# A recurrence on one Trainium2 core: the reciprocal of its caps moved behind the root, their clamp taken in the products

## The chip, the cores and the metric

The program runs on one core of a Trainium2 chip, as one launch. Its time is the device time in microseconds (us). The kernel before has a median of 1874.05 us over 3 runs (1873.61 to 1875.43). A profile is one further execution, recorded by the hardware profiler; its times are counted from the first instruction.

The engines are called TensorE (PE), the vector engine (DVE), ScalarE (ACT), GpSimd (POOL) and SyncE (SP), which here only issues DMAs. They run side by side and wait for each other by semaphores.

## What is computed

The reference is one layer of a perceiver: cross attention to a context, a gated delta rule over 32 tokens, and a mixture of 8 experts, each added to the input x of 32 x 32 x 512 elements. The change lies in the delta rule. For each of 32 sequences and 16 heads it carries two 64 x 64 matrices, `S_f` and `S_s`, which decay at different rates:

```python
def _cap(S):
    n = jnp.sqrt(jnp.sum(S * S, axis=(-2, -1), keepdims=True))
    return S / jnp.maximum(1.0, n / float(DK))

def step(carry, x):
    S_f, S_s = carry
    ...
    S_f = fdt[..., None, None] * S_f
    S_s = sdt[..., None, None] * S_s
    ...
    S_fc = _cap(S_f + rf * S_s)
    S_sc = _cap(S_s + rf * S_f)
    ot = fgt[..., None] * jnp.einsum('bhk,bhkv->bhv', qt, S_fc) + sgt[..., None] * jnp.einsum('bhk,bhkv->bhv', qt, S_sc)
    return ((S_fc, S_sc), ot)
```

The cap is the factor 1 / max(1, n / 64) by which a state is scaled down. It is multiplied with the decays (fd, sd) of the next token and with the output gates (fg, sg) of this one.

## The kernel before

The layer is a sequence of blocks with a barrier between any two of them: cross attention, the preparation of the delta rule, its recurrence, its outputs, then norm, routing and experts. The change is in the block `recurrence`, lines 974 to 1175, which the trace shows from about 806 to 1066 us.

The recurrence never forms the 64 x 64 matrices. The 512 pairs of sequence and head lie on 128 partitions, four to a partition (`SG` = 4), and a state is kept as coefficients over the tokens seen so far (`phi`, `psi`, up to 32 of them), with the products of keys (`G`) computed beforehand. Norms and products with the next key are quadratic and linear forms of those coefficients. `S_f` and `S_s` stand side by side, so a pair of caps is a tile of 2 x 4 values in each partition, 128x8 in the trace.

The loop runs over the tokens t = 0 to 31. In each step DVE does this, in the order in which the lines stand:

- L1126 to L1142: from the dots of the step before it makes the terms of the norms (`z`, `zz`), sums them (`n2`) and writes the squared norms, cut off at 0 from below, into `nm`. Between these instructions stand the `products` (L1112), which multiply `G` with the weights `pr` of the next key in blocks of 8 rows.
- ScalarE takes the root of `nm` into `root` (L1064) and signals `root_ready`.
- L1148: `sums(0)`, the sum over the first block of products (L1119). The number of blocks grows with t: one for t = 0 to 6, two for t = 7 to 14, three for t = 15 to 22, four for t = 23 to 30. In the last step, t = 31, there are no products and no sums.
- L1150: the root is raised to at least 1 (the clamp). L1151: `sums(1)`. L1153: the reciprocal, which writes `cap` and signals `psi_ready` to POOL.
- L1156: `sums(2)`. L1158: the caps times the next decays into `sc`. L1159: `sums(3)`.
- L1161 to L1172, then L1088, L1089 and L1093: the new `phi`, the dots, `psi` and the next `z` and `pr`, nearly all of them instructions with two tiles as inputs. A `sums` of a block that isn't there issues nothing.

DVE runs its instructions in order. Where one needs the result of an earlier one there is a wait on a semaphore (`need`), which ends when the earlier one has finished; otherwise the next instruction starts while the one before is still being finished.

POOL follows behind. For each t it waits for `psi_ready` and makes the step's output coefficients in four instructions that wait for one another: caps times gates (L1037), times `psi` (L1040), the sum of both (L1043), times a column of `G` (L1045). They count up `out_done`. The tiles `psi` and `cap` are rings of 8, so DVE, before it writes `psi` of step t, waits until POOL has finished step t - 8 (L1087). POOL begins only when SP's DMAs of zeros, which read from `outw`, have landed (L1030). In step 29 POOL also clears a tile of another stage (L1035).

TensorE and ScalarE make the output gates meanwhile: TensorE multiplies (L1056), ScalarE copies from step 8 on (L1068), and after its last root it runs eight activations (L1072). SP writes POOL's result to memory when `out_done` has reached its end (L1019). The block ends when all engines are done and these stores have landed.

Of the kernel before, what the change touches and what calls it, by code (L numbers as in the profile page):

```python
# [15 lines left out]
ALU = mybir.AluOpType  # L16
# [49 lines left out]
class Chain:  # L66
# [8 lines left out]
    def mark(self, ins):  # L75

        self.n += 1
        ins.then_inc(self.sem, 1)
        return self.n

    def need(self, n):

        self.eng.wait_ge(self.sem, self.base + n)
# [890 lines left out]
def recurrence(nc, d, ps, xnT, G, gt, phi, wz, rf, gate, wg, wo_in):  # L974
# [3 lines left out]
    with ExitStack() as ctx:  # L978
# [6 lines left out]
        z, zz, n2 = sb("r_z", [P, NZ, SG]), sb("r_zz", [P, SG, 3, NZ]), sb("r_n2", [P, 3, SG])  # L985
        pr, vp = [sb(f"r_pr{i}", [P, 2, SG, N]) for i in range(2)], sb("r_vp", [P, 2, SG, N])
        zr, sc = sb("r_zr", [P, 4, SG]), sb("r_sc", [P, 6, SG])
        dots = sb("r_dots", [P, 2, 2, SG, N])
        psi = [sb(f"r_psi{i}", [P, 2, SG, N]) for i in range(PSI)]
        cap = [sb(f"r_cap{i}", [P, 2, SG]) for i in range(PSI)]  # L990
        nm, root = sb("r_nm", [P, 2, SG]), sb("r_root", [P, 2, SG])
        cg, outs, outsum = sb("r_cg", [P, 2, SG]), sb("r_outs", [P, 2, SG, N]), sb("r_outsum", [P, SG, N])
        own, zeroed, psi_ready, out_done, stored = sem("r_own2"), sem("r_zeroed"), sem("r_psir"), sem("r_outd"), sem("r_stored")
        nm_ready, root_ready, blank_out = sem("r_nmr"), sem("r_rootr"), sem("r_blank_out")
        g_in, g_done, g_used, blocks_zero = sem("g_in"), sem("g_done"), sem("g_used"), sem("blocks_zero")
        POOL_STEPS = 4
        LATE = 8

        def bc(ap, shape):
# [2 lines left out]
        with nc.Block() as block:  # L1002
# [20 lines left out]
            @block.gpsimd  # L1023
            def _(pool):
                nc.gpsimd.memset(z[:, 0:NZ - 1, :], 0.0).then_inc(zeroed, 1)
                nc.gpsimd.memset(z[:, NZ - 1:NZ, :], 1.0).then_inc(zeroed, 1)
                nc.gpsimd.memset(ones[:, :], 1.0).then_inc(zeroed, 1)
                nc.gpsimd.memset(outw[:, :, :, :], 0.0).then_inc(zeroed, 1)
                pool.wait_ge(zeroed, 4)
                pool.wait_ge(blank_out, 32)  # L1030
                for t in range(N):
                    u, m, n = t % PSI, t + 1, t * POOL_STEPS
                    if t == N - 3:
                        pool.wait_ge(g_done, 2 * NT)
                        nc.gpsimd.memset(xnT[:, :, :], 0.0).then_inc(blocks_zero, 1)  # L1035
                    pool.wait_ge(psi_ready, t + 1)
                    nc.gpsimd.tensor_tensor(cg[:, :, :], cap[u][:, :, :], gt[:, :, 3:5, t].rearrange("p s e -> p e s"),  # L1037
                                            ALU.mult).then_inc(out_done, 1)
                    pool.wait_ge(out_done, n + 1)
                    nc.gpsimd.tensor_tensor(outs[:, :, :, 0:m], psi[u][:, :, :, 0:m], bc(cg[:, :, :, None], [2, SG, m]),  # L1040
                                            ALU.mult).then_inc(out_done, 1)
                    pool.wait_ge(out_done, n + 2)
                    nc.gpsimd.tensor_tensor(outsum[:, :, 0:m], outs[:, 0, :, 0:m], outs[:, 1, :, 0:m], ALU.add).then_inc(out_done, 1)  # L1043
                    pool.wait_ge(out_done, n + 3)
                    nc.gpsimd.tensor_tensor(outw[:, :, 0:m, t], outsum[:, :, 0:m], G[:, :, 0:m, 1, t], ALU.mult).then_inc(out_done, 1)  # L1045

            @block.tensor
# [27 lines left out]
            def _(dve):  # L1075
# [22 lines left out]
                for t in range(N):  # L1098
                    u, m, nxt = t % PSI, t + 1, t + 1
                    rows, parts, at = [], [], 0  # L1100
                    if nxt < N:
                        need(pr_ready)
                        rows = [(x, min(x + W, nxt + 1), min(x + W, nxt)) for x in range(0, nxt + 1, W)]
                        for lo, hi, cols in rows:
                            size = 2 * SG * (hi - lo) * cols
                            parts.append(prod[:, at:at + size].rearrange("p (a s i j) -> p a s i j", a=2, s=SG, i=hi - lo))
                            at += size

                    def products(x, a):
                        if x < len(rows):  # L1110
                            lo, hi, cols = rows[x]
                            ins = tt(parts[x][:, a], G[:, :, lo:hi, 2, 0:cols], bc(pr[nxt % 2][:, a, :, None, 0:cols], [SG, hi - lo, cols]), ALU.mult)  # L1112
                            return mark(ins)

                    def sums(x):
                        if x < len(rows):
                            lo, hi, cols = rows[x]
                            need(made[x])
                            return mark(red(vp[:, :, :, lo:hi].rearrange("p a s i -> p (a s) i"),  # L1119
                                            parts[x].rearrange("p a s i j -> p (a s) i j"), AX.X, ALU.add))  # L1120
                        return summed

                    made = [None] * 4
                    if dots_ready is not None:
                        need(dots_ready)
                        raw = mark(red(zr[:, :, :], dots[:, :, :, :, 0:t].rearrange("p a b s t -> p (a b) s t"), AX.X, ALU.add))  # L1126
                        products(0, 0)
                        need(raw)
                        z_ready = mark(tt(z[:, 2:6, :], zr[:, :, :], sc[:, 2:6, :], ALU.mult))
                    else:  # L1130
                        products(0, 0)
                    made[0] = products(0, 1)
                    if z_ready is not None:
                        need(z_ready)
                    terms = mark(tt(zz[:, :, :, :], wz[:, :, t, :, :],
                                    bc(z[:, :, :].rearrange("p k s -> p s k")[:, :, None, :], [SG, 3, NZ]), ALU.mult))
                    products(1, 0)
                    need(terms)
                    norms = mark(red(n2[:, :, :].rearrange("p r s -> p s r"), zz[:, :, :, :], AX.X, ALU.add))
                    made[1] = products(1, 1)  # L1140
                    need(norms)
                    ts(nm[:, :, :], n2[:, 0:3:2, :], 0.0, None, ALU.max).then_inc(nm_ready, 1)  # L1142
                    products(2, 0)
                    made[2] = products(2, 1)
                    products(3, 0)
                    made[3] = products(3, 1)
                    summed = None
                    summed = sums(0)  # L1148
                    dve.wait_ge(root_ready, t + 1)
                    root_kept = mark(ts(root[:, :, :], root[:, :, :], 1.0, None, ALU.max))  # L1150
                    summed = sums(1)  # L1151
                    need(root_kept)
                    nc.vector.reciprocal(cap[u][:, :, :], root[:, :, :]).then_inc(psi_ready, 1)  # L1153
                    if nxt == N:
                        break
                    summed = sums(2)  # L1156
                    dve.wait_ge(psi_ready, t + 1)
                    cd_ready = mark(tt(sc[:, 0:2, :], cap[u][:, :, :], gt[:, :, 1:3, nxt].rearrange("p s e -> p e s"), ALU.mult))  # L1158
                    summed = sums(3)  # L1159
                    need(cd_ready)  # L1160
                    phi_ready = mark(tt(phi[:, :, :, 0:m], psi[u][:, :, :, 0:m], bc(sc[:, 0:2, :, None], [2, SG, m]), ALU.mult))  # L1161
                    pairs = mark(tt(sc[:, 2:6, :].rearrange("p (a b) s -> p a b s", a=2), bc(sc[:, 0:2, None, :], [2, 2, SG]),
                                    bc(sc[:, None, 0:2, :], [2, 2, SG]), ALU.mult))
                    need(summed)
                    for a in range(2):
                        dots_ready = mark(tt(dots[:, a, :, :, 0:nxt], vp[:, :, :, 0:nxt], bc(pr[nxt % 2][:, a, None, :, 0:nxt], [2, SG, nxt]), ALU.mult))
                    need(phi_ready)
                    psi_done = spread_states(nxt)
                    need(pairs)
                    tt(z[:, 0:2, :], vp[:, :, :, nxt], sc[:, 0:2, :], ALU.mult)  # L1170
                    tt(z[:, 6:8, :], n2[:, 0:2, :], sc[:, 2:4, :], ALU.mult)
                    z_ready = mark(tt(z[:, 8:9, :], n2[:, 2:3, :], sc[:, 5:6, :], ALU.mult))  # L1172
                    if nxt + 1 < N:
                        need(psi_done)
                        pr_ready = weights(nxt + 1)
# [701 lines left out]
```

## Time and profile before

| what | before |
|---|---|
| median of 3 runs | 1874.05 us |
| lowest and highest | 1873.61 and 1875.43 us |
| the profiled execution | 1869.62 us |
| its span, first to last instruction | 1867.5 us |
| DVE busy | 1199.0 us, 64% of the span, 2644 instructions |
| POOL busy | 96.1 us, 5% of the span, 261 instructions |
| TensorE busy | 1538.5 us, 82% of the span |

The page's shares are averages over all the blocks of the layer. In the slices of the span that belong to the recurrence, DVE is busy in nine tenths and more, and TensorE goes from full to idle. A timeline row gives the start of an instruction (us from the span's start), its duration (us), its engine, its line, and the tiles that it writes and reads with their sizes; "x2" means that two instructions in a row stand in one line.

### The profile page before, as it was taken

To read this page: it belongs to the slowest core of one execution; us is meant where nothing else is said; L and a number is where in the kernel's file an instruction comes from. 1 tells how busy PE (TensorE), PEld (TensorE's weight loads), DVE (VectorE), ACT (ScalarE), POOL (GpSimd) and SP (SyncE) were. 2 spreads that over 40 slices of the span, in tenths; PEclk is the share of its full clock that TensorE was granted. 3 is DMA by queue.
4 is the path that set the end of the run, shared out by engine and by line. 5 is a ranking of instruction groups with operands and counts; after the bars stand their busy time and mean duration, and the time that the engine had idled before them with its cause. 6 is when DMAs were issued, how large, how long until landed. Compare 5 with 4: busy or idle time off the path is not lost. (4 is left out here: it accounts for less than half of the span.)

```text
span 1867.5 us, 22300 instructions
## 1 busy us (share of the span) xinstructions
PE 1538.5 (82%) x7255; PEld 1144.2 (61%) x7255; DVE 1199.0 (64%) x2644; ACT 713.3 (38%) x1364; POOL 96.1 (5%) x261
## 2 busy tenths in 40 slices
PE   6999999999799999349100089489999999999998
PEld 3888888888667767213000088466666666666664
DVE  4366555665336786999999756455655555556555
ACT  2343343333355455201000222155555555555552
POOL 0000000000000000022112100130000000000003
PEclk9999999999899999779555579689999999999999
DMA  3211011100241441450100231525605514426004
GB/s 119 80 35 33 18 34 34 34 24 10 95 66 44 81 80 41 70 180 1 45 0 0 69 83 36 192 96 209 208 18 203 208 56 165 160 72 207 13 17 141
DMA packets 134201, 152.94 MB, mean 82 GB/s; under 512 B 64096, under 2 KB 84960, under 8 KB 134112
## 3 DMA queue, kind: packets, MB, share of 16 engines
q1 hardware_dynamic: 128384, 137.68, 24.4%
q0 software_dynamic: 2560, 8.39, 1.4%
q10 hardware_dynamic: 3168, 5.77, 0.8%
q8 instruction: 45, 0.74, 0.2%
q14 instruction: 44, 0.36, 0.1%
HBM read 250.25 MB, written 31.33 MB: 151 GB/s over the span
## 5 line engine op out<-in xcount | busy, mean ns | idle before, releaser
L1758 DVE TENSOR_TENSOR gl<-w_gu,gh 128x2048 fp32r<-128x2048 f32 x138 | 290.5, 2106 | 6.8 <-ACT gh L1697 6.7
L1697 ACT CAST gh<-w_gu 128x2048 fp32r<-128x2048 f32 x138 | 242.0, 1755 | 41.8 <-PEq L1413 19.2
L1652 PE MATMUL bank<-w_d,hT 128*128 128x512 f32 x506 | 242.2, 597 | 8.8 <-ACT hT L1720 8.0
L1791 DVE TENSOR_TENSOR hid<-silu,bank 128x256 f32<-128x256 f32 x138 | 55.0, 399 | 264.6 <-ACT silu L1709 264.6
L1629 PE MATMUL bank<-gh,xh 128*128 128x512 f32 (+1 forms) x552 | 217.7, 394 | 1.7 <-DVE xl L1749 1.4
L1631 PE MATMUL bank<-gh,xl 128*128 128x512 f32 (+1 forms) x552 | 205.9, 373 | 0.0
L1630 PE MATMUL bank<-gl,xh 128*128 128x512 f32 (+1 forms) x552 | 205.5, 372 | 0.0
L1229 PE MATMUL bank<-o_v,xnT 128*128 128x64 f32 x256 | 36.1, 310 | 177.9 <-DMA o_v<-scratch_v_rows 177.9
L1229 PEld LDWEIGHTS bank<-o_v,xnT 128*128 128x128 f32 x256 | 35.8, 227 | 178.7 <-DMA o_v<-scratch_v_rows 178.7
L1652 PEld LDWEIGHTS bank<-w_d,hT 128*128 128x128 f32 x506 | 91.7, 189 | 82.0 <-issue 56.9
L1709 ACT ACTIVATE silu<-bank 128x256 f32<-128x256 f32 x138 | 50.6, 367 | 218.3 <-PE bank L1631 216.3
L539 DVE COPY probT<-bank 128x512 f32<-128x512 f32 x64 | 41.1, 683 | 127.9 <-PE bank L421 127.9
L1629 PEld LDWEIGHTS bank<-gh,xh 128*128 128x128 f32 x552 | 104.0, 188 | 22.7 <-issue 6.4
L1631 PEld LDWEIGHTS bank<-gh,xl 128*128 128x128 f32 x552 | 103.8, 188 | 19.3
L1630 PEld LDWEIGHTS bank<-gl,xh 128*128 128x128 f32 x552 | 104.3, 189 | 14.6
L1064 ACT ACTIVATE r_root<-r_nm 128x8 f32<-128x8 f32 x32 | 6.7, 208 | 275.2 <-DVE r_nm L1142 275.2
L1056 PE MATMUL bank<-w_kg,xnT 128*128 128x512 f32 x128 | 60.8, 619 | 52.8 <-DMA bg_row<-in_bg 52.8
L486 ACT ACTIVATE prob<-bank,neg_max 128x257 f32<-128x257 f32 x128 | 59.1, 474 | 74.1 <-DVE neg_max L521 74.1
L1112 DVE TENSOR_TENSOR r_prod<-r_gram,r_pr 128x512 f32<-128x512 f32 (+23 forms) x158 | 83.6, 547 | 0.0
L370 PE MATMUL bank<-xa_wkv_hi,ctx_hi 128*128 128x512 f32 x192 | 78.9, 411 | 0.6 <-PEq L280 0.6
L1056 PEld LDWEIGHTS bank<-w_kg,xnT 128*128 128x128 f32 x128 | 23.6, 195 | 88.4 <-DMA bg_row<-in_bg 53.0
L1639 PEld LDWEIGHTS bank<-ident,hid 128*128 128x128 f32 x253 | 35.4, 140 | 65.9 <-issue 49.8
(296 smaller groups left out, 3097.1 us busy)
## 6 DMA issues: line engine op xcount, KB each, us to landing
w_gu<-in_gate_proj SPq DMA_DIRECT2D x46, 1024.0 KB
w_gu<-in_up_proj SPq DMA_DIRECT2D x46, 1024.0 KB
w_d<-in_down_proj SPq DMA_DIRECT2D x46, 1024.0 KB
w_gu<-in_gate_proj SPq DMA_DIRECT2D x23, 768.0 KB
w_gu<-in_up_proj SPq DMA_DIRECT2D x23, 768.0 KB
w_d<-in_down_proj SPq DMA_DIRECT2D x23, 768.0 KB
ctx_raw<-in_ctxT SPq DMA_DIRECT2D x32, 385.5 KB, 3.7
scratch_x_slots<-r_outw SPq DMA_DIRECT2D x1, 5888.0 KB, 19.3
```

Source lines behind the costliest of these rows:

```text
L370: pe.matmul(bank, hi(k), other_hi(k), start=(k == 0), stop=False)
L486: nc.scalar.activation(prob[s][:, c, :], ps[c][:, 0:M], ACT.Exp, bias=neg_max[s][:, c:c + 1], accum_out=total[s][:, c:c + 1]).then_inc(exp ...
L1056: pe.matmul(ps[n % 8], xnT[:, k, t * P:(t + 1) * P], wg[:, k, hf * 512:(hf + 1) * 512], start=(k == 0), stop=False)
L1112: ins = tt(parts[x][:, a], G[:, :, lo:hi, 2, 0:cols], bc(pr[nxt % 2][:, a, :, None, 0:cols], [SG, hi - lo, cols]), ALU.mult)
L1229: mm = pe.matmul(ps[O_BANK + 2 * s + h // 8][:, (h % 8) * DK:(h % 8 + 1) * DK], outw[s][:, h, :], v_row[s][:, h, :], start=True, stop=True)
L1629: pe.matmul(bank, xh[s % 2][:, k, :], hi, start=(k == 0), stop=False)
L1630: pe.matmul(bank, xh[s % 2][:, k, :], lo, start=False, stop=False)
L1631: mm = pe.matmul(bank, xl[s % 2][:, k, :], hi, start=False, stop=(k == KC - 1))
L1652: mm = pe.matmul(bank, hT[n % 2][:, c, :], w_d[:, b * (BLK // P) + c, :], start=(b == 0 and c == 0), stop=(b == NB - 1 and c == cs[-1]))
L1697: nc.scalar.copy(gh[n % RING][:, :, :, 0:bw].rearrange("p k a f -> p (k a) f"), w_gu[:, :, :, b * BLK:b * BLK + bw].rearrange("p k a f -> ...
L1758: nc.vector.tensor_tensor(gl[n % RING][:, :, :, 0:bw].rearrange("p k a f -> p (k a) f"), w_gu[:, :, :, b * BLK:b * BLK + bw].rearrange("p ...
L1791: nc.vector.tensor_tensor(hid[n % 2][:, 0:bw], silu[n % 2][:, 0:bw], ps[GU_BANK + n % 3][:, bw:2 * bw], ALU.mult).then_inc(hid_done, 1)
```

## The change

The clamp of the root (L1150) goes. The reciprocal stands right behind the wait for the root, so ahead of `sums(1)`. What it now writes can be above 1, so the minimum with 1 is taken where the caps are used: on DVE within the product with the decays, which becomes one scalar_tensor_tensor (minimum with the constant, then multiply) and stands behind `sums(1)` instead of behind `sums(2)`; on POOL by an instruction of its own ahead of the product with the gates, so that a step has five instructions there. The squared norm is cut off at 0.25 instead of 0, so that the reciprocal of a zero root is never taken.

```diff
-        POOL_STEPS = 4
+        POOL_STEPS = 5
...
-                    nc.gpsimd.tensor_tensor(cg[:, :, :], cap[u][:, :, :], gt[:, :, 3:5, t].rearrange("p s e -> p e s"),
+                    nc.gpsimd.tensor_scalar(cg[:, :, :], cap[u][:, :, :], 1.0, None, ALU.min).then_inc(out_done, 1)
+                    pool.wait_ge(out_done, n + 1)
+                    nc.gpsimd.tensor_tensor(cg[:, :, :], cg[:, :, :], gt[:, :, 3:5, t].rearrange("p s e -> p e s"),
                                             ALU.mult).then_inc(out_done, 1)
-                    pool.wait_ge(out_done, n + 1)
+                    pool.wait_ge(out_done, n + 2)
                     nc.gpsimd.tensor_tensor(outs[:, :, :, 0:m], psi[u][:, :, :, 0:m], bc(cg[:, :, :, None], [2, SG, m]),
                                             ALU.mult).then_inc(out_done, 1)
-                    pool.wait_ge(out_done, n + 2)
+                    pool.wait_ge(out_done, n + 3)
                     nc.gpsimd.tensor_tensor(outsum[:, :, 0:m], outs[:, 0, :, 0:m], outs[:, 1, :, 0:m], ALU.add).then_inc(out_done, 1)
-                    pool.wait_ge(out_done, n + 3)
+                    pool.wait_ge(out_done, n + 4)
                     nc.gpsimd.tensor_tensor(outw[:, :, 0:m, t], outsum[:, :, 0:m], G[:, :, 0:m, 1, t], ALU.mult).then_inc(out_done, 1)
...
-                    ts(nm[:, :, :], n2[:, 0:3:2, :], 0.0, None, ALU.max).then_inc(nm_ready, 1)
+                    ts(nm[:, :, :], n2[:, 0:3:2, :], 0.25, None, ALU.max).then_inc(nm_ready, 1)
...
                     summed = sums(0)
                     dve.wait_ge(root_ready, t + 1)
-                    root_kept = mark(ts(root[:, :, :], root[:, :, :], 1.0, None, ALU.max))
-                    summed = sums(1)
-                    need(root_kept)
                     nc.vector.reciprocal(cap[u][:, :, :], root[:, :, :]).then_inc(psi_ready, 1)
                     if nxt == N:
                         break
+                    summed = sums(1)
+                    dve.wait_ge(psi_ready, t + 1)
+                    cd_ready = mark(stt(sc[:, 0:2, :], cap[u][:, :, :], 1.0, gt[:, :, 1:3, nxt].rearrange("p s e -> p e s"), ALU.min, ALU.mult))
                     summed = sums(2)
-                    dve.wait_ge(psi_ready, t + 1)
-                    cd_ready = mark(tt(sc[:, 0:2, :], cap[u][:, :, :], gt[:, :, 1:3, nxt].rearrange("p s e -> p e s"), ALU.mult))
                     summed = sums(3)
                     need(cd_ready)
```

## Rows read from the trace of the kernel before

**Rows 1.** Busy time by stretch: PE, PEld, DVE, ACT, POOL, then clock, DMA, GB/s.

```profile
951.00:1054.70 103.70, 0.00 (x0) 0.00 (x0) 103.46 (x238) 2.14 (x9) 16.81 (x33) 0.50 0.00 0
```

**Rows 2.** Timeline of DVE, step t=1: start, duration, line, tiles.

```profile
813.28 0.17 DVE L1150 TENSOR_SCALAR r_root<-r_root 128x8 f32<-128x8 f32 x1 [0.17 <-ACT r_root L1064]
813.49 0.20 DVE L1153 RECIPROCAL r_cap<-r_root 128x8 f32<-128x8 f32 x1
813.72 0.17 DVE L1158 TENSOR_TENSOR r_sc<-r_cap,r_gates 128x8 f32<-128x8 f32 x1
813.93 0.17 DVE L1161 TENSOR_TENSOR r_phi<-r_psi,r_sc 128x16 f32<-128x16 f32 x1
...
815.01 0.18 DVE L1126 TENSOR_REDUCE r_zr<-r_dots 128x16 f32<-128x32 f32 x1
```

**Rows 3.** Timeline of DVE, step t=15.

```profile
882.81 0.15 DVE L1150 TENSOR_SCALAR r_root<-r_root 128x8 f32<-128x8 f32 x1
882.88 1.20 DVE L1119 TENSOR_REDUCE r_vp<-r_prod 128x64 f32<-128x1024 f32 x1
884.01 0.18 DVE L1153 RECIPROCAL r_cap<-r_root 128x8 f32<-128x8 f32 x1
884.12 0.23 DVE L1119 TENSOR_REDUCE r_vp<-r_prod 128x8 f32<-128x128 f32 x1
884.27 0.15 DVE L1158 TENSOR_TENSOR r_sc<-r_cap,r_gates 128x8 f32<-128x8 f32 x1
884.46 0.29 DVE L1161 TENSOR_TENSOR r_phi<-r_psi,r_sc 128x128 f32<-128x128 f32 x1
...
886.70 0.42 DVE L1126 TENSOR_REDUCE r_zr<-r_dots 128x16 f32<-128x256 f32 x1
```

**Rows 4.** Timeline of DVE, step t=29.

```profile
1035.96 0.16 DVE L1158 TENSOR_TENSOR r_sc<-r_cap,r_gates 128x8 f32<-128x8 f32 x1
1036.04 1.89 DVE L1119 TENSOR_REDUCE r_vp<-r_prod 128x56 f32<-128x1680 f32 x1
1037.85 0.40 DVE L1161 TENSOR_TENSOR r_phi<-r_psi,r_sc 128x240 f32<-128x240 f32 x1
...
1040.23 0.65 DVE L1126 TENSOR_REDUCE r_zr<-r_dots 128x16 f32<-128x480 f32 x1
```

**Rows 5.** Instructions of L904 (preparation): ns min/median/max, first and last start.

```profile
L904 DVE SCALAR_TENSOR_TENSOR r_tmp<-r_gates,r_kap x4: 191/191/192, 574.5 to 771.2; 128x32 f32<-128x32 f32 x4
```

**Rows 6.** Timeline of POOL, step t=15.

```profile
884.28 0.23 POOL L1037 TENSOR_TENSOR r_cg<-r_cap,r_gates 128x8 f32<-128x8 f32 x1 [5.97 <-DVE r_cap L1153]
884.58 0.43 POOL L1040 TENSOR_TENSOR r_outs<-r_psi,r_cg 128x128 f32<-128x128 f32 x1
...
885.50 0.35 POOL L1045 TENSOR_TENSOR r_outw<-r_outsum,r_gram 128x64 f32<-128x64 f32 x1
```

**Rows 7.** Timeline of DVE, step t=22.

```profile
948.27 0.39 DVE L1158 TENSOR_TENSOR r_sc<-r_cap,r_gates 128x8 f32<-128x8 f32 x1
...
950.76 0.54 DVE L1126 TENSOR_REDUCE r_zr<-r_dots 128x16 f32<-128x368 f32 x1
```

**Rows 8.** Busy time of L1158 alone, t=23 to 30: DVE (instructions), clock, DMA, GB/s.

```profile
958.00:1052.00 94.00, 2.21 (x8) 0.50 0.00 0
```

**Rows 9.** Groups of POOL's instructions by line: busy us, mean ns, idle before.

```profile
L1424 POOL TENSOR_SCALAR_AFFINE_SELECT before_m<-ones_m 128x128 f32<-128x128 f32 x1 | 0.3, 295 | 0.1
```

**Rows 10.** Timeline: the end of POOL's step t=0, and DVE's psi of t=8.

```profile
833.95 0.26 POOL L1045 TENSOR_TENSOR r_outw<-r_outsum,r_gram 128x4 f32<-128x4 f32 x1
...
837.03 0.24 DVE L1088 SCALAR_TENSOR_TENSOR r_psi<-r_phi,r_rf 128x36 f32<-128x36 f32 x1
```

**Rows 11.** Timeline of ACT at the stage's end, and busy time by stretch (as rows 1).

```profile
1058.13 7.68 ACT L1072 ACTIVATE o_gate<-o_gate 128x1024 f32<-128x1024 f32 x8
...
1065.40:1065.60 0.20, 0.00 (x0) 0.00 (x0) 0.00 (x0) 0.20 (x1) 0.00 (x0) 0.50 0.15 41
```

**Rows 12.** Busy time by stretch in the routing (columns as rows 1).

```profile
1187.00:1224.00 37.00, 17.89 (x83) 17.73 (x84) 15.31 (x46) 3.72 (x3) 8.86 (x8) 0.50 0.73 270
```

## The prediction

> **What bounds the kernel now.** The change touches one stage, the recurrence, which runs from about 806 to 1066 us of a span of 1867.5 us. I read the table of busy time by stretch first. From 951 us to the end of the loop the vector engine (DVE) is busy 103.46 of 103.70 us, while TensorE does nothing and POOL works 16.81 us [rows 1]. So the stage is one chain of small DVE instructions, and a nanosecond saved there ends the stage a nanosecond earlier, unless another engine becomes late. The second view is the timeline of DVE, read for pitches (start to start), not durations. An instruction whose input comes from the one before starts 0.21 to 0.23 us behind it (L1150, L1153, L1158, L1161 in step t=1) [rows 2]; one that needs nothing of its neighbour starts after 0.07 to 0.11 us (L1150 to L1119, L1153 to L1119, in t=15; L1158 to L1119, 0.08, in t=29) [rows 3, 4]. The change trades pitches of the first kind for pitches of the second.
>
> **The order of instructions, step by step.** How many sums stand behind the root depends on the step: one for t=0 to 6, two for 7 to 14, three for 15 to 22, four for 23 to 30, none for 31.
> - t=0 to 6. The chain is clamp, reciprocal, product, phi; the clamp goes and its pitch of 0.21 us with it [rows 2]: 7 x 0.21 = 1.5 us. If the root is late, the reciprocal waits for it as the clamp did, so nothing is lost there.
> - t=7 to 14. Before, behind the first sum: 0.07 (clamp) + S (second sum) + 0.23 (reciprocal, bare) + 0.21 (product, bare). After: 0.11 (reciprocal, with the sum behind it) + S + 0.21. Difference 0.19: 8 x 0.19 = 1.5 us. The shortest S, 0.13 at t=7, and the 0.11 make 0.24 and so just cover the reciprocal's 0.23.
> - t=15 to 22. Before: 0.07 + 1.13 + 0.11 + S + 0.19, the last being the bare product, 884.27 to 884.46; after: 0.11 + 1.13 + 0.08 + S, as the product now has the third sum behind it [rows 3, 4]. Difference 0.18: 8 x 0.18 = 1.4 us.
> - t=23 to 30. The product had the fourth sum behind it already and only the clamp's slot goes: 8 x 0.07 = 0.6 us.
>
> Together 5.0 us. The product becomes a scalar_tensor_tensor with a constant. The nearest row is L904, the same instruction with the constant -2: 191 ns for 32 elements [rows 5], where the plain product L1161 takes 0.17 us for 16 [rows 2]; I take no extra. Were its slot 0.06 us longer, 31 steps would cost 1.9 us; it can hardly be cheaper.
>
> **POOL's work under other DVE work.** POOL starts its chain 0.27 us behind the reciprocal (884.01 to 884.28 in t=15) and ends it at 1.84 us (885.50 + 0.35) [rows 3, 6]. DVE instructions that read two tiles get longer beside it: L1158, always 128x8, takes 0.15 us in t=15 and 0.39 in t=22 [rows 3, 7], and its last eight take 2.21 us where 8 x 0.16 = 1.3 would do [rows 8]. The sums keep their length beside it: 1.20 us for 1024 elements at t=15, ahead of POOL's work, and 1.89 for 1680 at t=29, with POOL's last instruction beside it, both about 1.1 ns an element and a fixed rest [rows 3, 4]. I measure the loss as the time from L1158 to the next step's L1126: 1.29 us at t=1, where POOL is still idle [rows 2], and 2.38 + 0.20 = 2.58 at t=29, where POOL has finished [rows 4]; a straight line between them gives 1.94 at t=15 and 2.26 at t=22. Measured are 2.43 and 2.49 [rows 3, 7]. The loss is 0.49 in the first and 0.23 in the last of the eight steps t=15 to 22, falling evenly but for small bumps, in sum 3.0 us.
>
> With the reciprocal moved ahead of the second sum, POOL starts 1.2 us earlier against everything that follows. Its chain grows by one instruction that the trace doesn't have on POOL. The bounds are the nearest one-input row, 0.295 us for 128x128 (L1424) [rows 9], and the 0.23 us of L1037 for the 8 columns, both inputs [rows 6]; a memset-like 0.1 would be the low end. I take a pitch of 0.28, near L1037, whose shape it has.
> - t=15 to 22: the chain then ends 2.1 to 2.3 us behind the reciprocal. L1161 follows at 0.11 + 1.13 + 0.08 + S, that is 1.47 at t=15 (S=0.15) and about 2.9 at t=22. The overlap falls from 0.66 us to nothing by t=20, about 1.9 us over the eight steps where it was 1.6 in t=15 alone. At 0.49 us lost for 1.58 of overlap in t=15, and rather more per us where only its end overlaps, I expect 1.1 us to stay: 1.9 us gained, between 0 and 3.0.
> - t=23 to 30: the moved product meets POOL's second product at 1.24 us behind the reciprocal; that one starts at 0.57 before (884.58) and 0.85 after, takes 0.43 in t=15 and somewhat more with the longer rows, and so ends at 1.3 to 1.45 [rows 6], so the product loses at most 0.1, and in the last few steps only; over the eight steps 0.9 was lost before [rows 8]. I take a gain of 0.7, between 0.1 and 0.9.
> - t=7 to 14: POOL starts earlier by S and ends later by 0.28, and its products still lie under the same run of two-input instructions. I take no change; the bounds are a loss of the new instruction in full, 8 x 0.21 = 1.7, and a gain of 0.7, where a longer S hides the first part.
> - POOL first waits for stores of zeros; its first step ends at 834.21 [rows 10], when DVE is in its eighth, and it works off about nine steps without a pause. Nine more instructions of 0.28 us are 2.5 us more of crowding; at the 0.31 us per us of t=15 that is 0.8 us if DVE ran nothing but two-input instructions there; its steps hold sums and waits too, so I charge 0.3, at most 0.8.
>
> **What waits behind.** POOL's result frees the buffers that DVE writes eight steps later (L1087). The tightest case is t=8: POOL ends its first step at 834.21 and DVE arrives at 837.03 [rows 10]. Afterwards DVE is there 1.7 us earlier and POOL 0.28 later, so 0.9 us remain and nothing waits. In the last step POOL's chain is 0.28 longer and DVE's 0.21 shorter. The stage ends with ScalarE's gates, at 1058.13 + 7.68 = 1065.81 us, which start behind the last root; the stores of POOL's result have their last bytes between 1065.4 and 1065.6 [rows 11]. These move together to within 0.07 us, so I charge nothing, and 0.1 if the stores should end last. No DMA is moved. SP's stores wait for the last POOL step alone.
>
> Sum: 5.0 + 1.9 + 0.7 + 0 - 0.3 = 7.3 us. The profiled execution took 1869.62 us and would take 1862.3, its span 1860.2. The median of the runs shown is 4.43 us above the profiled one; I carry the saving over to it: 1874.05 - 7.3 = 1866.7.
>
> **The rivals.**
> (a) The overlap only moves. POOL, starting earlier, takes the moved product and the run behind it as often as before and the fifth instruction is paid in full in t=7 to 14: 5.0 - 1.7 - 0.8 = 2.5 us, 1871.6. For it: an L1158 that lies beside POOL did go from 0.15 to 0.39 [rows 7]. Against: by t=20 the sums outlast the chain. The Trainium skill (SBUF — State Buffer, Who interferes with whom) says that a Vector instruction with two SBUF inputs and a GpSimd one that reads SBUF shut each other out, while a reduction never does; that speaks against adding the fifth instruction, and the rows agree in both parts.
> (b) A bare dependence costs nothing of its own, and only the clamp's slot is saved: 31 x 0.07 = 2.2 us, 1871.9. Against it stand 0.21 to 0.23 us against 0.07 to 0.11 [rows 2, 3]. The Trainium skill (VectorE: DVE Perf Modes, The DRAIN you can't avoid) measured copies with and without a semaphore after each at the same total, since the next one waits for the pipe in any case; by that rule the reordering is worth nothing, and the trace disagrees for instructions this small.
> (c) POOL's minimum is far slower than its neighbours. Above 0.28 + 0.9 = 1.2 us for its first call DVE waits at L1087; at 5 us the wait is 3.8 us and 3.5 us of saving are left, 1870.6. Nothing in the rows is that slow [rows 6, 9].
> (d) Slower: TensorE's clock. Between 1187 and 1224 us the granted clock is 0.50, the 1.2 GHz level [rows 12]; it then rises, and the experts, bound by TensorE, begin. If it rose later against the work, each us at half speed there would cost about 0.5 us. From 15 us later on the saving is gone, and from 22 us, a rise at about 1246, the kernel is over 3.7 us slower: 1877.8. For it: the stage's end moves and what TensorE did before doesn't. Against: the idle time ahead gets shorter, not longer, and the three runs lie within 1.8 us.
>
> **How the numbers follow.** A change of 0.2%, 3.7 us, is about what a measurement of this kernel can tell from none. I give my forecast 0.75, (a) 0.10, (b) 0.06, (c) 0.04, (d) 0.05. The forecast alone spans a saving of 5.0 (no relief from POOL) to 9.6 us (5.0 + 3.0 + 0.9 + 0.7), 1864.4 to 1869.1. With 0.9 us for the spread of the runs below, and stretched to (a) above, the range is 1863.5 to 1871.8. Faster: the forecast and a third of (a), 0.78. Same: the rest of (a), (b) and (c), 0.17. Slower: (d), 0.05.
>
> **What would show it.** In the profile after: no L1150 row, the reciprocal 0.11 us ahead of the second sum from t=7 on, a step of t=2 shorter by 0.21 us; the product at 0.15 to 0.25 us in t=23 to 30 where the mean was 0.28; the time from L1161 to L1126 back on the straight line from t=20; POOL's minimum near 0.2 us; the gates starting at about 1050.8. The prediction is wrong if the loop ends 5 us earlier or less, which would put (a) or (b) in its place, if DVE shows idle time at L1088 near 835 us (c), or if the loop ends 7 us earlier and the end doesn't (d).

## The result and the profile after

The kernel after has a median of 1867.02 us over 7 runs (1864.98 to 1869.41), the kernel before 1874.05 us over the 7 runs that stand beside them (1873.61 to 1881.41). The ratio of the means is 0.9953, with a 95% interval of 0.9938 to 0.9968, that of the medians 0.9962: faster by about half a percent. 1866.7 us was predicted. The profiled execution of before, 1869.62 us, is shorter than all seven of its runs, so the two profiled times differ by less than the medians, by 4.6 us.

| | before | after |
|---|---|---|
| median | 1874.05 us | 1867.02 us |
| the profiled execution | 1869.62 us | 1864.98 us |
| its span | 1867.5 us | 1863.2 us |
| the loop: first to last start of the squared norm (L1142, after L1144) | 248.78 us | 240.91 us |
| of it t=0 to 6, 7 to 14, 15 to 22, 23 to 30 | 27.58, 46.67, 71.75, 102.78 | 26.18, 44.64, 67.95, 102.14 |
| the loop's last squared norm to the next block | 9.98 us | 10.09 us |

The loop's row is what the change acts on, so experiments are compared by it. In the four groups of steps it saved 1.40, 2.03, 3.80 and 0.64, in sum 7.87 us. Lines of the program moved a little: L1152 is the reciprocal, L1157 the product with its minimum, L1121 a sum, L1128 the former L1126, and on POOL L1037 is the new minimum, L1039, L1042, L1045 and L1047 are the four instructions that were there before.

The profile of after, part 1 of the page (busy time, share of the span, instructions):

```profile
PE 1541.8 (83%) x7255; PEld 1146.5 (62%) x7255; DVE 1191.7 (64%) x2612; ACT 713.4 (38%) x1364; POOL 104.2 (6%) x293
```

DVE has 32 instructions fewer (the clamps), POOL 32 more. Busy time by stretch of after, columns as in [rows 1]: the end of the loop, then L1157 alone in t=23 to 30, which answers to [rows 8].

```profile
947.50:1048.20 100.70, 0.00 (x0) 0.00 (x0) 100.46 (x224) 2.14 (x9) 18.59 (x41) 0.50 0.00 0
...
948.50:1049.00 100.50, 2.17 (x8) 0.50 0.00 0
```

DVE is still the bound: 100.46 us busy of 100.70. The second line is where the prediction missed: the eight products take 2.17 us, where they took 2.21 before. The timeline of after, DVE and POOL, steps t=1, 15, 22 and 30, POOL's first step (834.39) and the stage's end; it answers to [rows 2, 3, 6, 7, 10, 11]:

```profile
814.39 0.20 DVE L1152 RECIPROCAL r_cap<-r_root 128x8 f32<-128x8 f32 x1 [0.17 <-ACT r_root L1066]
814.63 0.17 DVE L1157 SCALAR_TENSOR_TENSOR r_sc<-r_cap,r_gates 128x8 f32<-128x8 f32 x1
814.83 0.18 DVE L1161 TENSOR_TENSOR r_phi<-r_psi,r_sc 128x16 f32<-128x16 f32 x1
...
834.39 0.47 POOL L1037 TENSOR_SCALAR r_cg<-r_cap 128x8 f32<-128x8 f32 x1 [23.39 <-DMA scratch_y_slots<-r_outw]
...
880.70 0.19 DVE L1152 RECIPROCAL r_cap<-r_root 128x8 f32<-128x8 f32 x1
880.81 1.16 DVE L1121 TENSOR_REDUCE r_vp<-r_prod 128x64 f32<-128x1024 f32 x1
881.89 0.16 DVE L1157 SCALAR_TENSOR_TENSOR r_sc<-r_cap,r_gates 128x8 f32<-128x8 f32 x1
881.97 0.28 DVE L1121 TENSOR_REDUCE r_vp<-r_prod 128x8 f32<-128x128 f32 x1
882.17 0.36 DVE L1161 TENSOR_TENSOR r_phi<-r_psi,r_sc 128x128 f32<-128x128 f32 x1
...
884.14 0.42 DVE L1128 TENSOR_REDUCE r_zr<-r_dots 128x16 f32<-128x256 f32 x1
...
880.97 0.23 POOL L1037 TENSOR_SCALAR r_cg<-r_cap 128x8 f32<-128x8 f32 x1 [5.04 <-DVE r_cap L1152]
881.29 0.21 POOL L1039 TENSOR_TENSOR r_cg<-r_cg,r_gates 128x8 f32<-128x8 f32 x1
881.58 0.40 POOL L1042 TENSOR_TENSOR r_outs<-r_psi,r_cg 128x128 f32<-128x128 f32 x1
882.06 0.32 POOL L1045 TENSOR_TENSOR r_outsum<-r_outs 128x64 f32<-128x64 f32 x1
882.46 0.37 POOL L1047 TENSOR_TENSOR r_outw<-r_outsum,r_gram 128x64 f32<-128x64 f32 x1
...
942.79 0.33 DVE L1161 TENSOR_TENSOR r_phi<-r_psi,r_sc 128x184 f32<-128x184 f32 x1
...
944.84 0.54 DVE L1128 TENSOR_REDUCE r_zr<-r_dots 128x16 f32<-128x368 f32 x1
...
1041.20 0.19 DVE L1152 RECIPROCAL r_cap<-r_root 128x8 f32<-128x8 f32 x1
1041.31 1.17 DVE L1121 TENSOR_REDUCE r_vp<-r_prod 128x64 f32<-128x1024 f32 x1
1042.39 0.32 DVE L1157 SCALAR_TENSOR_TENSOR r_sc<-r_cap,r_gates 128x8 f32<-128x8 f32 x1
...
1042.08 0.60 POOL L1042 TENSOR_TENSOR r_outs<-r_psi,r_cg 128x248 f32<-128x248 f32 x1
...
1051.58 7.68 ACT L1074 ACTIVATE o_gate<-o_gate 128x1024 f32<-128x1024 f32 x8
1059.94 3.60 ACT L1276 CAST wo_hi<-w_kg 128x4096 fp32r<-128x4096 f32 x1 [0.69 <-PEq L1002]
```

What the reader is to see there:
- A slot is the time from an instruction's start to the next one's. The reciprocal with a sum behind it takes a slot of 0.11 us (880.70 to 880.81), the product with a sum behind it 0.08 (881.89 to 881.97); in t=1, where each waits for the one before, the slots are still 0.24 and 0.20.
- In t=15 POOL starts 0.27 us behind the reciprocal as before, but that is now 1.2 us ahead of `phi`, and L1042 runs beside the sum of 1.16 us. That sum is no longer than the 1.20 us of [rows 3], where POOL had nothing to do beside it. POOL's chain takes 2.13 us from the reciprocal's start (882.46 + 0.37 - 880.70).
- From `phi` to L1128 it is 1.97 us in t=15, where the prediction's straight line gives 1.74 (its 1.94 less the product's 0.20), so 0.23 of crowding (DVE's instructions made longer by POOL's) are left; in t=22 it is 2.05, where the line gives 2.06, and the crowding is gone.
- In t=30 the product stands at 1042.39 while POOL's L1042 runs from 1042.08 to 1042.68; it ends at 1042.71 and takes 0.32 us instead of 0.16.

### The profile page after: what moved, and what is told of

Read it like the earlier page. It is cut to its first block and busy times, and to the rows that moved or that the text cites. A ratio compares the mean times of both kernels' runs of the same rounds, so it can differ in the third digit from the quotient of the medians.

```text
span 1863.2 us, 22300 instructions
## 1 busy us (share of the span) xinstructions
PE 1541.8 (83%) x7255; PEld 1146.5 (62%) x7255; DVE 1191.7 (64%) x2612; ACT 713.4 (38%) x1364; POOL 104.2 (6%) x293
```

## The experiments

All of them are compared by the loop, in us, in one profiled execution each:

| kernel | loop | t=0-6 | t=7-14 | t=15-22 | t=23-30 | its time |
|---|---|---|---|---|---|---|
| before | 248.78 | 27.58 | 46.67 | 71.75 | 102.78 | 1869.62 |
| e2: fifth POOL instruction alone | 249.05 | 27.56 | 46.37 | 72.47 | 102.65 | 1874.97 |
| e3: e2 and the clamp away | 246.11 | 26.16 | 45.99 | 71.90 | 102.06 | 1871.20 |
| after | 240.91 | 26.18 | 44.64 | 67.95 | 102.14 | 1864.98 |
| after, once more | 241.00 | 26.17 | 44.70 | 67.97 | 102.16 | 1870.40 |
| e1: after without POOL's minimum | 240.06 | 26.14 | 44.02 | 68.21 | 101.69 | 1865.47 |
| e9: after with two minima on POOL | 240.23 | 26.17 | 44.21 | 68.59 | 101.26 | 1864.57 |
| e6: after, product behind the third sum | 240.64 | 26.15 | 44.29 | 68.94 | 101.26 | 1872.14 |
| e7: after, product's place by the step | 239.86 | 26.17 | 44.44 | 67.98 | 101.27 | 1864.91 |
| e4: before, POOL idle | 241.72 | 27.51 | 43.65 | 68.75 | 101.81 | 1868.25 |
| e5: after, POOL idle | 236.36 | 26.15 | 41.78 | 67.19 | 101.24 | 1863.23 |

The kernel after, profiled twice, repeats its loop to within 0.09 us, so differences of a few tenths can be read there; the time column can't be read that finely, as the last experiment shows.

**POOL taken out of both kernels (e4, e5).** The prediction rests on two separate gains, a shorter order on DVE and less crowding by POOL. With POOL idle only the first can be there. The same edit in both kernels; the output coefficients of the recurrence are left out:

```diff
-        POOL_STEPS = 4
+        POOL_STEPS = 1
...
-                    nc.gpsimd.tensor_tensor(cg[:, :, :], cap[u][:, :, :], ...
...
+                    nc.gpsimd.memset(outsum[:, 0:1, t:t + 1], 0.0).then_inc(out_done, 1)
```

> The kernel before with POOL's instructions of each step replaced by one clear of a single column, which reads nothing (the output of the recurrence is left out). Measure: the loop from first to last nm. Theory: all that POOL took from DVE comes back, some 3.1 us in t=7 to 14, 3.0 in t=15 to 22 and 0.9 in t=23 to 30; 241.8 us, and L1158 takes 0.15 to 0.17 us in every step. Rival (the long steps are long for their size, not for POOL): 248 us.

> The kernel after with POOL's instructions replaced in the same way (the output of the recurrence is left out). The difference to the kernel before with POOL idle is the worth of the order alone. Theory: 5.0 us less (1.5, 1.5, 1.4 and 0.6 us in the four groups of steps), 236.8 us. Rival (the whole saving of 7.9 us is the order's): 7.9 us less, with 0.9 us in t=23 to 26. Rival (a bare dependence costs nothing): 2.2 us less, 0.07 in every step.

Measured: 241.72 and 236.36, where 241.8 and 236.8 were expected, so the order alone is worth 5.36 us: 1.36, 1.87, 1.56 and 0.57 in the four groups. What POOL costs is the rest of each kernel's loop: 7.06 us before (0.07, 3.02, 3.00, 0.97) and 4.55 us after (0.03, 2.86, 0.76, 0.90). So 2.51 us of the saving are POOL's, and 2.24 of these fall in t=15 to 22. That the order alone makes up the whole saving is out, and so is that a bare dependence costs nothing, which allows 2.2 us.

**The fifth instruction alone (e2).** Before, with POOL's minimum added and DVE's order kept:

```diff
-        POOL_STEPS = 4
+        POOL_STEPS = 5
...
+                    nc.gpsimd.tensor_scalar(cg[:, :, :], cap[u][:, :, :], 1.0, None, ALU.min).then_inc(out_done, 1)
+                    pool.wait_ge(out_done, n + 1)
```

> The kernel before with POOL's chain of after: the minimum as a fifth instruction, DVE untouched. Measure: the loop from first to last nm, 248.78 us before. Theory: the longer chain lies longer under the instructions with two inputs in t=7 to 22 (2 us), and the first nine steps, worked off in one go, crowd DVE for 2.5 us more (0.5 us); 251 us. Rival (POOL is off DVE's path and its length doesn't matter): 248.8 us.

Measured: 249.05, 0.27 us more than before, made up of -0.02, -0.30, +0.72 and -0.13; the theory gave 251, its rival 248.8. The theory that a longer POOL chain costs DVE time in proportion falls. In t=27 to 30 the product, which took 0.16 us in each step before, took 0.25 to 0.31; in t=23 to 26, where it took 0.33 to 0.44, it took 0.15, 0.19, 0.20 and 0.22. The steps in which it is held up have changed places.

**The clamp taken away alone (e3).** From e2, of the change's order only the clamp's part (and with it the minimum in the product and the 0.25); the reciprocal stays behind the second sum and the product behind the third:

```diff
-                    root_kept = mark(ts(root[:, :, :], root[:, :, :], 1.0, None, ALU.max))
                     summed = sums(1)
-                    need(root_kept)
                     nc.vector.reciprocal(cap[u][:, :, :], root[:, :, :]).then_inc(psi_ready, 1)
```

> The clamp goes, everything else of the order stays as before: the reciprocal behind the second sum, the product (with its minimum) behind the third, POOL with its fifth instruction. Theory: half of the order's gain comes from the clamp and half from the reciprocal's early place. From the loop of the kernel with the fifth POOL instruction alone, 249.05 us, go 7 x 0.20 in t=0 to 6 and 24 x 0.07 later: a loop of 246.0 us, in groups 26.2, 45.8, 71.9 and 102.1. Rival: the clamp is all, and the early reciprocal brings nothing: 241.0 us as in the changed kernel. Second rival: without the early reciprocal the clamp's slot is filled by the reciprocal's own wait: only t=0 to 6 gain, 247.7 us.

Measured: 246.11, against 246.0 by the theory and 241.0 and 247.7 by its rivals; the groups are 26.16, 45.99, 71.90 and 102.06 against 26.2, 45.8, 71.9 and 102.1. From e2 to e3 the clamp is worth 2.94 us; from e3 to after the early places of the reciprocal and of the product are together worth the other 5.20, of which 3.95 in t=15 to 22 and 1.35 in t=7 to 14. In t=23 to 30 they are worth -0.08. The kernel e6 below has the reciprocal early and the product late, and so parts them: from e3 to e6 the reciprocal's place alone is worth 5.47 us (0.01, 1.70, 2.96 and 0.80 in the four groups), and from e6 to after the product's is worth +0.99 in t=15 to 22 and -0.88 in t=23 to 30. In t=7 to 14 e6 and after differ by 0.35 with the same instructions there, so the 1.70 is uncertain by as much.

**POOL's minimum taken out of the changed kernel (e1).** POOL uses the caps unclamped, so the output of the recurrence lacks the minimum; the rest is as after.

```diff
-        POOL_STEPS = 5
+        POOL_STEPS = 4
...
-                    nc.gpsimd.tensor_scalar(cg[:, :, :], cap[u][:, :, :], 1.0, None, ALU.min).then_inc(out_done, 1)
-                    pool.wait_ge(out_done, n + 1)
-                    nc.gpsimd.tensor_tensor(cg[:, :, :], cg[:, :, :], ...
+                    nc.gpsimd.tensor_tensor(cg[:, :, :], cap[u][:, :, :], ...
```

> The kernel after, with the minimum on POOL left out, so that POOL's chain is the four instructions of before (the output gates then use caps that may be above 1; the loop on DVE is unchanged). Measure: the loop from the first to the last nm instruction, 248.78 us before and 240.91 after. Theory (a DVE instruction with two inputs that starts while a POOL instruction runs ends only with it): POOL's column sum now begins 1.15 us behind the reciprocal at t=23 and the moved product starts at 1.19, so the product takes about 0.36 us in t=23 to 25 and, as the output product grows longer, only 0.16 from t=27 on, the reverse of after (0.22 rising to 0.32). Loop 241.0 us, within 0.7 of after. Rival (each POOL instruction costs DVE something wherever it lies): the product takes 0.16 to 0.2 in all steps and the loop 238 to 239 us.

Measured: 240.06, just outside the expected 0.7 of after, so the instruction costs 0.85 us in sum, but not evenly: t=15 to 22 is 0.26 us slower without it, where the product takes 0.19 us rising to 0.34 (0.16 to 0.21 in after). The product took 0.36 us in t=23, 0.39 in t=24 and 0.16 from t=25 on; 0.36 had been expected for t=25 too. The timeline of this kernel, t=24, 25 and 26; here L1155 is the product and L1043 POOL's sum of both parts:

```profile
960.92 0.53 POOL L1040 TENSOR_TENSOR r_outs<-r_psi,r_cg 128x200 f32<-128x200 f32 x1
961.53 0.40 POOL L1043 TENSOR_TENSOR r_outsum<-r_outs 128x100 f32<-128x100 f32 x1
...
961.56 0.39 DVE L1155 SCALAR_TENSOR_TENSOR r_sc<-r_cap,r_gates 128x8 f32<-128x8 f32 x1
...
973.43 0.46 POOL L1043 TENSOR_TENSOR r_outsum<-r_outs 128x104 f32<-128x104 f32 x1
973.46 0.16 DVE L1155 SCALAR_TENSOR_TENSOR r_sc<-r_cap,r_gates 128x8 f32<-128x8 f32 x1
...
985.66 0.45 POOL L1043 TENSOR_TENSOR r_outsum<-r_outs 128x108 f32<-128x108 f32 x1
...
985.67 0.16 DVE L1155 SCALAR_TENSOR_TENSOR r_sc<-r_cap,r_gates 128x8 f32<-128x8 f32 x1
```

In t=24 POOL's sum is ahead by 0.03 us, and DVE's product ends at 961.95, 0.02 behind it. In t=25 POOL's sum is again ahead by 0.03 us in the printed hundredths, but now DVE runs at its full speed and POOL's sum takes 0.46 us, where it takes 0.41 in after; in t=26, where the longer L1040 has brought the two within a hundredth, the product takes 0.16 us again. So what the product costs is decided by whether POOL's instruction has a head start of some 0.03 us, and then by how much of it is left.

**One more instruction on POOL (e9).** If that is so, a useless further instruction that shifts POOL's product with `psi` behind DVE's product makes t=23 to 30 faster. A second, identical minimum:

```diff
-        POOL_STEPS = 5
+        POOL_STEPS = 6
...
+                    nc.gpsimd.tensor_scalar(cg[:, :, :], cap[u][:, :, :], 1.0, None, ALU.min).then_inc(out_done, 1)
+                    pool.wait_ge(out_done, n + 2)
```

> The kernel after with the minimum on POOL made twice, so that its chain is 0.32 us longer ahead of the product with psi. Theory (who starts first keeps the other waiting to its end): POOL's product with psi would begin 1.20 us behind the reciprocal and the moved DVE product begins at 1.19, a near tie: either DVE is first and takes 0.16 us in t=15 to 30, where it took up to 0.32, or POOL is first and it takes 0.5 to 0.7; nothing in between. If DVE is first, the steps t=23 to 30 together take 101.3 us (102.14 after) although POOL has more to do. Rival (each POOL instruction costs DVE a fixed share): the product stays at 0.2 to 0.35 us and the loop gets 1 us or more longer than 240.9.

Measured: 101.26 in t=23 to 30, 0.88 us less than after, which is all that POOL costs there (e5 has 101.24); from t=15 on every product takes 0.15 to 0.17 us. In t=15 to 22 it is 0.64 us more than after, and the loop is 240.23, 0.68 less. The expectation had called it a near tie and left open which engine comes first. The timeline of this kernel in t=30, where L1159 is the product and L1044 POOL's product with `psi`:

```profile
1042.63 0.16 DVE L1159 SCALAR_TENSOR_TENSOR r_sc<-r_cap,r_gates 128x8 f32<-128x8 f32 x1
...
1042.64 0.62 POOL L1044 TENSOR_TENSOR r_outs<-r_psi,r_cg 128x248 f32<-128x248 f32 x1
```

DVE starts 0.01 us ahead and takes 0.16 us, where after has 0.32 [the row at 1042.39 above].

**Another place for the product (e6, e7).** e6 puts it behind the third sum in all steps, as before; e7 does so only where there are four blocks:

```diff
                     summed = sums(1)
-                    dve.wait_ge(psi_ready, t + 1)
-                    cd_ready = mark(stt(sc[:, 0:2, :], ...
+                    if len(rows) < 4:
+                        dve.wait_ge(psi_ready, t + 1)
+                        cd_ready = mark(stt(sc[:, 0:2, :], ...
                     summed = sums(2)
+                    if len(rows) == 4:
+                        dve.wait_ge(psi_ready, t + 1)
+                        cd_ready = mark(stt(sc[:, 0:2, :], ...
```

> The kernel after with the moved product put back behind the third sum in all steps; the reciprocal stays ahead of the second sum. This takes one of the two moves back. Theory: t=15 to 22 lose the 0.18 us a step that came from covering the product, 1.4 us in sum; t=23 to 30 win 0.9 us, since the product then stands clear of POOL; t=0 to 14 stay; loop 241.4 us. Rival (the gain of t=15 to 22 came from POOL's earlier start alone, the product's place is worth nothing): t=15 to 22 as after, 67.95 us, and the loop 240.0 us.

> The kernel after, with one line's place made to depend on the step: where there are four sums, the moved product stands behind the third sum again (as before), where there are three or fewer it stays behind the second. Theory: in t=23 to 30 POOL's longer chain ends 2.45 to 2.6 us behind the reciprocal, the product then starts at 2.8 us and is free of it: 0.16 us in each of the eight steps where it takes 0.22 to 0.32 in the kernel after, 0.9 us less; loop from first to last nm 240.0 us where it was 240.91. Rival (the longer product is the price of its two operations, not of POOL): still 0.22 to 0.32, loop 240.9 us.

Measured for e6: 240.64, between the 241.4 of the theory and the 240.0 of its rival; t=23 to 30 wins the 0.88 us, and t=15 to 22 loses 0.99, not the expected 1.4; there the product stands bare ahead of `phi` again, as before. In t=7 to 14, where both kernels have the same instructions in the same order, it is 0.35 us shorter than after: how POOL's backlog falls against DVE there isn't the same in each kernel, so a few tenths of that group explain nothing. Measured for e7: 239.86, the shortest loop of those that do the whole work; every product takes 0.16 or 0.17 us from t=23 on. The timeline of e7 in t=30, where L1162 is the moved product:

```profile
1040.61 0.60 POOL L1042 TENSOR_TENSOR r_outs<-r_psi,r_cg 128x248 f32<-128x248 f32 x1
...
1041.81 0.51 POOL L1047 TENSOR_TENSOR r_outw<-r_outsum,r_gram 128x124 f32<-128x124 f32 x1
...
1042.57 0.17 DVE L1162 SCALAR_TENSOR_TENSOR r_sc<-r_cap,r_gates 128x8 f32<-128x8 f32 x1
```

POOL has ended at 1042.32, a quarter of a microsecond before the product starts. Over five rounds e7 has a median of 1866.12 us (1864.84 to 1867.19), 0.9935 of before, 95% interval 0.9918 to 0.9952. The kernel after beside it, on the same chip, has 1868.09 us and 0.9938 [0.9921, 0.9956]. The loop of e7 is 1.14 us shorter than in that kernel's profile; the times can't tell the two apart.

**The changed kernel once more.** The loop saved 7.87 us, but the span of the profiled execution only 4.3. Is something outside the loop slower, or does that differ from one execution to the next?

> The kernel after, unchanged, on the same chip as the runs beside it, as the yardstick for them. Both theories: loop from first to last nm within 0.3 us of 240.9 us; the time outside of the loop, 1618.7 us in the profile of before and 1622.3 in that of after, falls somewhere in 1618 to 1626 us.

Measured: a span of 1868.7 us and a loop of 241.00, so 1627.7 us outside the loop, where the first profile of the same kernel has 1863.2 - 240.91 = 1622.3. The expectation of 1618 to 1626 was missed, and by that the answer is plain: the same kernel differs by 5.4 us outside the loop, more than the 3.6 that was to be explained (before has 1867.5 - 248.78 = 1618.7). Over the kernels of the table this time goes from 1618.7 to e6's 1870.4 - 240.64 = 1629.8 us; before has the shortest, but its profiled execution is also its fastest. Over seven runs each, the medians lie 7.03 us apart and the means 8.87, about what the loop saved.

## Why the prediction came out

**The sum.** The loop was to become 7.3 us shorter and became 7.87 shorter; the median was to fall by 7.3 and fell by 7.03. The second agreement is partly luck: the runs of after alone stand in a range of 4.4 us. The terms are judged by the loop:

| term | predicted | measured |
|---|---|---|
| order, t=0-6, 7-14, 15-22, 23-30 | 1.5, 1.5, 1.4, 0.6 | 1.36, 1.87, 1.56, 0.57 |
| POOL's crowding, t=15-22 | 1.9 | 2.24 |
| POOL's crowding, t=23-30 | 0.7 | 0.07 |
| POOL's crowding, t=0-14 with the backlog | -0.3 | +0.20 |
| sum | 7.3 | 7.87 |

**The step that failed** is the gain of 0.7 us in t=23 to 30, with its sentence that the moved product loses at most 0.1 us, and in the last few steps only. Measured is 0.07. The product did leave the place where POOL's last instruction had held it up, but met POOL's product with `psi` in all eight steps and took 0.22 to 0.32 us in them, 0.90 us in sum more than eight times 0.16. The prediction let the two miss each other by hundredths. It took a pitch of 0.28 us for the minimum, and 0.32 was measured (880.97 to 881.29), so L1042 starts 0.88 us behind the reciprocal; at t=30 it takes 0.60 us and ends at 1.48, with the blocked product 0.03 later. The product arrives at 1.19, not at 1.24, and without POOL would be done at 1.35. The difference, 0.16, is what t=30 lost. The lower end that the prediction gave this gain, 0.1, was missed too, by 0.03. The sum still came out because other terms were sized too low: 0.36 us in the order, 0.34 in t=15 to 22 and 0.50 in t=0 to 14. That they made up for the 0.63 missing here is luck.

**The crowding in t=15 to 22** was sized 0.3 too low. Its size before, estimated as 3.0 from a straight line through two steps, is 3.00 by e4; what would stay was taken as 1.1 and is 0.76. The line itself held: from t=20 on `phi` to L1128 is within 0.02 us of it.

**The order** was right to 0.4 us in sum. In t=7 to 14 each step saved 0.23 instead of 0.19; the runs don't split that further. The scalar_tensor_tensor costs no more than the plain product: in e5, without POOL, each takes 0.15 to 0.17 us, as the plain product does in e4.

**The backlog** cost nothing that shows: t=7 to 14 is 2.86 us longer by POOL after and 3.02 before. POOL's first minimum took 0.47 us, its first step ended 0.72 us before DVE came to the `psi` of t=8 (836.02 and 836.74), and that instruction (L1088 before, L1090 after) never waited for POOL's results in either kernel. So rival (c), a slow minimum, is out.

**Rivals (a) and (b).** For (a) the loop would have been 2.5 us shorter; e2 shows why the fifth instruction isn't paid in full: it shifts POOL's chain against DVE's and moves the loss to other steps, +0.27 us in sum. In one group (a) was right, t=23 to 30: there the overlap only moved. For (b) e4 and e5 decide, 5.36 against 2.2 us; in t=23 to 30, where only the clamp's slot goes, they differ by 0.57, so of the 1.87 and 1.56 in the two groups before it an estimated 1.30 and 0.99 are the reordering's. The Trainium skill (VectorE: DVE Perf Modes, The DRAIN you can't avoid) reports that a semaphore after each of eight copies added nothing to their total. By that the reordering would be worth nothing, and these runs disagree for instructions of 128x8 with a sum to put behind them; a chain with its semaphores left out wasn't run. The same section adds that an instruction which isn't held starts earlier, and with that the slots of 0.08 and 0.11 us agree.

**Rival (d) and the end.** The gates start at 1051.58, 6.55 us earlier, with a loop that began 1.31 later; 1050.8 was predicted without that offset. From the last squared norm to the next block it is 0.11 us more than before, the size of the 0.1 that was named for the case that the stores end last. They do, and did before: ScalarE waits at the block's end for 0.58 us behind its gates before, 0.69 after, 1.00 in e9, where POOL has one instruction more, and only 0.27 in e5, where POOL's work is left out. SP, which waits for the stores, then waits only 0.2 us for the other engines before and after, and 2.0 us in e5. So the prediction's reading that the stage ends with the gates was off by some 0.3 us, which cost the sum 0.1 us. The granted clock of TensorE rises somewhat later against the work in the first profile of after. Busy time by stretch, columns as in [rows 1]; before first, then after:

```profile
1223.00:1225.00 2.00, 2.00 (x16) 2.00 (x14) 2.00 (x2) 2.00 (x2) 1.69 (x2) 0.73 0.52 201
1225.00:1227.00 2.00, 2.00 (x20) 2.00 (x19) 2.00 (x2) 1.04 (x1) 1.70 (x2) 1.00 0.34 131
```

```profile
1217.00:1219.00 2.00, 2.00 (x13) 2.00 (x12) 2.00 (x2) 2.00 (x2) 1.70 (x2) 0.59 0.63 246
1219.00:1221.00 2.00, 2.00 (x20) 2.00 (x20) 2.00 (x1) 1.28 (x1) 1.69 (x2) 1.00 0.31 123
```

A mean of 0.73 over 2 us at the levels 0.5 and 1.0 (1.2 and 2.4 GHz) puts the rise at 1224.1, that is 157.7 us behind the start of the block after the recurrence (1066.38); after it is at 1218.6, and 158.7 behind 1059.94. One microsecond later, not the 15 from which (d) would decide; in the second profile of after (a mean of 0.67 from 1219 to 1221, a block start at 1062.62) it is 157.7 again. The remaining microseconds outside the loop aren't settled: the second profile of after shows that they differ without an edit.

## What to carry to other kernels

On a chain of small vector instructions, count slots from start to start: an instruction that waits for its neighbour costs some 0.2 us, and one with independent work behind it about 0.1, so put the long independent ones (here the sums) behind each link of the chain. Where a second engine holds up the vector engine's instructions, as POOL does here, don't ask how much work it has but what it is doing in the hundredths of a microsecond in which each short one starts, and move those to where it is idle or put its work beside instructions that it doesn't disturb, here the sums. Judge such a change by the stage that it acts on: its saving of 7 us isn't far from the 5.4 us by which the two profiles of after differ outside of it.

## What was unexpected of the hardware

- A short DVE instruction that finds POOL some 0.03 us or more into an instruction isn't slowed in proportion, it is held: the product of 128x8 ends 0.02 to 0.03 us behind POOL's instruction (961.95 behind 961.93 in e1, 1042.71 behind 1042.68 in after), however long it has to wait. A larger one ends later: `phi` of t=18 in after, 128x152, ends at 905.92, 0.16 behind POOL's instruction in the rows below. With a start ahead of POOL's (e9), or up to that 0.03 behind (e1, t=25 and 26), the product takes its 0.16 us. The Trainium skill (SBUF — State Buffer, Who interferes with whom) says that a Vector instruction with two SBUF inputs contends with a GpSimd one that reads SBUF, and that the order of issue decides who blocks. These rows agree, up to those last hundredths.
- Instructions with one input are held too: L1144, which writes the squared norms from one tile, takes 0.15 to 0.17 us in e5 from t=1 on, and 0.25 in t=10 of after, where it ends at 849.52, 0.02 behind POOL's. Other kernels here have such steps too, all between t=8 and t=12. The sums aren't held: each takes the same in after and in e5 to within 0.02 us. Nor does POOL's clear, which reads nothing, hold the product: in e7 the product of t=28 starts at 1013.78, within that clear (L1035, 1013.41, 3.51 us long), and takes 0.16 us. The timeline of after, t=10 and t=18:

```profile
849.14 0.36 POOL L1047 TENSOR_TENSOR r_outw<-r_outsum,r_gram 128x36 f32<-128x36 f32 x1
...
849.27 0.25 DVE L1144 TENSOR_SCALAR r_nm<-r_n 128x8 f32<-128x8 f32 x1
...
905.37 0.39 POOL L1047 TENSOR_TENSOR r_outw<-r_outsum,r_gram 128x76 f32<-128x76 f32 x1
905.51 0.41 DVE L1161 TENSOR_TENSOR r_phi<-r_psi,r_sc 128x152 f32<-128x152 f32 x1
```

- More work on POOL can make DVE faster: e9 has one instruction more per step than after, and takes 0.88 us less in t=23 to 30 (101.26 against 102.14).
- The time outside the loop differs by 5.4 us between two profiles of the same kernel (1622.3 and 1627.7), and by up to 11.1 us between all of them (1618.7 to 1629.8).
